# FFN passes on integer grids: the rounding done by ScalarE's conversion to integers, and one DVE grid made two quads ahead

**Trace summary.** How to read it: one execution, slowest core, us unless ns; L and a number is a source line. 1 busy time by engine, 2 the same in 40 slices (tenths; PEclk the granted TensorE clock), 3 DMA queues, 4 the chain that set the end, 5 groups by cost and what they waited for, 6 DMA issues and landing times. The chain is left out here.

```text
span 1583.2 us, 28105 instructions
## 1 busy us (share of the span) xinstructions
PE 1182.9 (75%) x8831; PEld 774.7 (49%) x8831; DVE 1112.0 (70%) x5293; ACT 816.7 (52%) x1675; POOL 446.8 (28%) x625
## 2 busy tenths in 40 slices
PE   1878999999985576647494777778777737599974
PEld 0456666666655232212392554545545527466653
DVE  2487666666679467989755999999999950266535
ACT  1455555555542238857553555454555524377751
POOL 0022232323222000000005444443434320167760
PEclk9999999999997798879797676675666757699997
DMA  7000000000000800000000000000000304011100
GB/s 195 17 21 13 14 25 13 25 13 25 14 14 1 106 0 0 0 0 0 1 0 10 11 17 16 11 21 11 20 12 18 80 11 82 24 39 46 47 28 11
DMA packets 69977, 40.09 MB, mean 25 GB/s; under 512 B 38666, under 2 KB 62676, under 8 KB 69844
## 3 DMA queue, kind: packets, MB, share of 16 engines
q1 hardware_dynamic: 68276, 35.32, 9.9%
q10 hardware_dynamic: 1568, 3.18, 0.6%
HBM read 26.73 MB, written 11.76 MB: 24 GB/s over the span
## 5 line engine op out<-in xcount | busy, mean ns | idle before, releaser
L1672 DVE MATCH_REPLACE8 at_rest<-at_m,at_rest 128x64 f32<-128x64 f32 x768 | 150.4, 208 | 0.0
L833 DVE TENSOR_TENSOR at_sd<-at_s,at_mk 128x512 f32<-128x512 f32 x64 | 44.1, 690 | 135.3 <-PE at_s L683 135.0
L782 POOL TENSOR_TENSOR at_pr<-at_sd,at_sm 128x512 f32<-128x512 f32 x64 | 67.0, 1047 | 190.5 <-DVE at_sm L844 190.5
L1384 PE MATMUL at_ring<-at_ht,g_m 128*96 128x512 f32 x128 | 106.8, 985 | 11.1 <-ACT at_ht L1456 11.1
L1670 DVE MAX8 at_m<-at_rest 128x8 f32<-128x64 f32 x768 | 106.2, 210 | 0.9
L1433 PE MATMUL at_f<-g_film,at_ut 97*128 97x256 f32 x128 | 63.5, 648 | 47.1 <-ACT at_ut L1495 47.1
L1398 PEld LDWEIGHTS at_s<-at_ctxt,at_qm 98*128 98x128 f32 x512 | 76.1, 230 | 33.0 <-issue 27.5
L1564 POOL TENSOR_TENSOR at_df<-at_so,at_rest 128x512 f32<-128x512 f32 x32 | 40.5, 1265 | 182.8 <-ACT at_rest L1477 182.8
L751 ACT COPY at_pts<-at_pt 128x512 f32<-128x512 f32 x64 | 37.5, 586 | 104.1 <-PE at_pt L691 104.1
L1039 PE MATMUL gate_p<-ffn_h_t,g_up_t 128*128 (+1 forms) x96 | 59.0, 765 | 36.0 <-DVE ffn_peak L1091 30.7
L1398 PE MATMUL at_s<-at_ctxt,at_qm 98*128 98x64 f32 x512 | 75.5, 311 | 12.3 <-ACT at_ctxt L1458 11.4
(11 more groups left out here) (309 smaller groups left out, 3186.1 us busy)
## 6 DMA issues: line engine op xcount, KB each, us to landing
at_ctxn<-in_ctx SPq DMA_DIRECT2D x32, 192.0 KB, 2.6
at_mk<-mask_rows SPq DMA_DIRECT2D x16, 256.0 KB, 3.6
skewed_taps<-g_taps_sb SPq DMA_DIRECT2D x1, 4096.0 KB, 32.5
mix_tb<-skewed_taps SPq DMA_DIRECT2D x16, 256.0 KB, 4.7
out<-g_x SPq DMA_DIRECT2D x16, 256.0 KB, 2.5
u_t<-at_ut ACTq DMA_DIRECT2D x16, 194.0 KB
mx_ut<-u_t SPq DMA_DIRECT2D x16, 194.0 KB
g_x<-in_x SPq DMA_DIRECT2D x2, 512.0 KB, 6.0
```

The lines of the kernel that those rows point to most:

```text
L782: pool.tensor_tensor(pr[:, t % 2, :, :], sd[:, n % DEEP, :, :], sm[:, n % DEEP, :].unsqueeze(2).to_broadcast([P, 8, SEQ]), ALU.mult).then_ ...
L1384: last = pe.matmul(slot[0:C, :], g.m1[:, k - 1, :], ht[:, x.u, :], start=True, stop=True)
L1672: last = dve.match_replace(rest[:, x.par, k, :], m8[:, x.par, k, r, :], src[:, x.par, k, :], -3.0e38)
```

**Starting point.**

| | us |
|---|---|
| median of 3 runs | 1587.65 (1585.13 to 1589.8) |
| profiled execution, its own time | 1584.99 |
| profiled execution, span | 1583.2 |
| busy: PE / PEld | 1182.9 / 774.7 |
| busy: DVE / ACT / POOL | 1112.0 / 816.7 / 446.8 |

**Computes.**

```python
def _L0_ffn_ref(x, w_gate, w_up, w_down):
    def act_qdq(x):                       # ACT_BITS = 16: qmax = 32767
        scale = jnp.maximum(jnp.max(jnp.abs(x)) / qmax, 1e-12)
        return jnp.clip(jnp.round(x / scale), -qmax - 1.0, qmax) * scale
    def fixed_qdq_u16(x):
        scale = 1.0 / 65536.0
        return jnp.clip(jnp.round(x / scale), 0.0, 65535.0) * scale
...
    x = act_qdq(x)
    up = act_qdq(x @ lpbq_dequant(w_up).T)
    gate = act_qdq(x @ lpbq_dequant(w_gate).T)
    sig = fixed_qdq_u16(jax.nn.sigmoid(gate))
    gate = act_qdq(gate * sig)
    o = act_qdq(gate * up)
    return o @ lpbq_dequant(w_down).T
```

**Change tried.** In `gate_max` DVE makes the grid of quad q+2, no longer q+1, before the maximum of quad q. In `gate` the gate value is written by one ScalarE activation straight to int16 (it was two activations in f32); the sigmoid is rounded by a third ScalarE activation that writes int32 (it was a DVE operation), and DVE clips it within the product. The product is then in units of 1/65536, which `scale_dve` takes into the unit by its new argument. In `up` the two ScalarE activations write int16, and the DVE operation that subtracted `MAGIC` from `ut` is gone. `down` is as before. The memsets of the constants in `gate` and `up`, and the waits for them, are gone.

```diff
--- before.py
+++ after.py
@@ -21,6 +21,7 @@
 
 F32 = mybir.dt.float32
 I32 = mybir.dt.int32
+I16 = mybir.dt.int16
 U8 = mybir.dt.uint8
 ALU = mybir.AluOpType
 ACT = mybir.ActivationFunctionType
@@ -934,13 +935,13 @@
 H_IN, H_UP, H_GATE, H_GATED, H_OUT = range(5)
 
 
-def scale_dve(dve, st, f, kinds, peak_ready, top_ready, unit_of=(), row=0):
+def scale_dve(dve, st, f, kinds, peak_ready, top_ready, unit_of=(), row=0, grid=1.0):
 
 
     n = len(kinds)
     dve.tensor_reduce(f.top[:, 0:n], f.peak[:, row:row + n, :], X, ALU.max).then_inc(peak_ready, 1)
     k = slice(kinds[0], kinds[0] + n)
-    st.then(dve.memset(f.unit[:, k], 1.0))
+    st.then(dve.memset(f.unit[:, k], grid))
     for other in unit_of:
         st.then(dve.tensor_tensor(f.unit[:, k], f.unit[:, k], f.scale[:, other:other + 1], ALU.mult))
     dve.wait_ge(top_ready, 1)
@@ -1002,13 +1003,14 @@
 
             def body(j, u):
                 q = 2 * j + u
-                if not (isinstance(q, int) and q == QUADS - 1):
-                    grid(q + 1)
+                if not (isinstance(q, int) and q >= QUADS - 2):
+                    grid(q + 2)
                 dve.wait_ge(kept, q + 1)
                 dve.tensor_reduce(f.peak[:, 0, bass.ds(q, 1)], f.act_piece(q), XY, ALU.max,
                                   apply_absolute_value=True).then_inc(peaked, 1)
             scale_dve(dve, st, f, [H_IN], in_peak, in_top)
             grid(0)
+            grid(1)
             over_pairs(dve, body)
             dve.wait_ge(peaked, QUADS)
             scale_dve(dve, st, f, [H_GATE], peak_ready, top_ready)
@@ -1020,14 +1022,15 @@
     f = g.f
     with ExitStack() as stack:
         m = Memory(nc, stack, "gate")
-        made, shifted, gridded, sig_ready, rounded, gated, up_peaked, peaked, peak_ready, top_ready, dve_st = (
-            m.sem(n) for n in ("made", "shifted", "gridded", "sig_ready", "rounded", "gated", "up_peaked", "peaked",
-                               "peak_ready", "top_ready", "dve_st"))
+        made, gridded, sig_ready, rounded, gated, up_peaked, peaked, peak_ready, top_ready = (
+            m.sem(n) for n in ("made", "gridded", "sig_ready", "rounded", "gated", "up_peaked", "peaked",
+                               "peak_ready", "top_ready"))
+        dve_st = m.sem("dve_st")
         up_peak_ready, up_top_ready = m.sem("up_peak_ready"), m.sem("up_top_ready")
         group = [m.ps(f"p{i}", (P, IC, 512)) for i in range(2)]
-        gt = m.sb("gt", (P, 2, IC, QN))
-        sg = m.sb("sg", (P, 2, IC, QN))
-        magic = m.sb("magic", (P, 2))
+        gt = m.sb("gt", (P, 2, IC, QN), I16)
+        sg = m.sb("sg", (P, IC, QN))
+        sq = m.sb("sq", (P, 2, IC, QN), I32)
         block = stack.enter_context(nc.Block())
 
         @block.tensor
@@ -1042,28 +1045,22 @@
 
         @block.scalar
         def _(act):
-            def shift(j, u):
+            def grid(j, u):
                 q = 2 * j + u
                 wait(act, gated, q - 1)
-                act.activation(gt[:, u, :, :], f.act_piece(q), ACT.Identity, scale=f.inv[:, H_GATE:H_GATE + 1],
-                               bias=magic[:, 0:1]).then_inc(shifted, 1)
-
-            def grid(j, u):
-
-                act.wait_ge(shifted, 2 * j + u + 1)
-                act.activation(gt[:, u, :, :], gt[:, u, :, :], ACT.Identity, bias=magic[:, 1:2]).then_inc(gridded, 1)
+                act.activation(gt[:, u, :, :], f.act_piece(q), ACT.Identity,
+                               scale=f.inv[:, H_GATE:H_GATE + 1]).then_inc(gridded, 1)
 
             def body(j, u):
                 q = 2 * j + u
-                more = not (isinstance(q, int) and q == QUADS - 1)
                 act.wait_ge(gridded, q + 1)
-                act.activation(sg[:, u, :, :], gt[:, u, :, :], ACT.Sigmoid,
+                wait(act, rounded, q)
+                act.activation(sg[:, :, :], gt[:, u, :, :], ACT.Sigmoid,
                                scale=f.scale[:, H_GATE:H_GATE + 1]).then_inc(sig_ready, 1)
-                if more:
-                    shift(j + u, 1 - u)
+                if not (isinstance(q, int) and q == QUADS - 1):
                     grid(j + u, 1 - u)
-            act.wait_ge(dve_st, 2)
-            shift(0, 0)
+                act.wait_ge(sig_ready, q + 1)
+                act.activation(sq[:, u, :, :], sg[:, :, :], ACT.Identity, scale=65536.0).then_inc(rounded, 1)
             grid(0, 0)
             over_pairs(act, body)
 
@@ -1083,26 +1080,20 @@
 
             def body(j, u):
                 q = 2 * j + u
-                dve.wait_ge(sig_ready, q + 1)
-                s = sg[:, u, :, :]
-
-                dve.tensor_scalar(s, s, 65535.0 / 65536, 192.0, ALU.min, ALU.add).then_inc(rounded, 1)
                 dve.wait_ge(made, q + 1)
                 dve.tensor_reduce(f.peak[:, 0, bass.ds(q, 1)], group[u][:, :, :], XY, ALU.max,
                                   apply_absolute_value=True).then_inc(up_peaked, 1)
                 dve.wait_ge(rounded, q + 1)
-                dve.scalar_tensor_tensor(out=f.act_piece(q), in0=s, scalar=192.0, in1=gt[:, u, :, :],
-                                         op0=ALU.subtract, op1=ALU.mult).then_inc(gated, 1)
+                dve.scalar_tensor_tensor(out=f.act_piece(q), in0=sq[:, u, :, :], scalar=65535.0, in1=gt[:, u, :, :],
+                                         op0=ALU.min, op1=ALU.mult).then_inc(gated, 1)
                 if not (isinstance(q, int) and q == 0):
                     peak(q - 1)
-            st.then(dve.memset(magic[:, 0:1], MAGIC))
-            st.then(dve.memset(magic[:, 1:2], -MAGIC))
             over_pairs(dve, body)
             peak(QUADS - 1)
             dve.wait_ge(peaked, QUADS)
             dve.wait_ge(up_peaked, QUADS)
             scale_dve(dve, st, f, [H_UP], up_peak_ready, up_top_ready)
-            scale_dve(dve, st, f, [H_GATED], peak_ready, top_ready, unit_of=(H_GATE,), row=1)
+            scale_dve(dve, st, f, [H_GATED], peak_ready, top_ready, unit_of=(H_GATE,), row=1, grid=1.0 / 65536)
 
 
 def up(nc, a, g):
@@ -1110,13 +1101,12 @@
     f = g.f
     with ExitStack() as stack:
         m = Memory(nc, stack, "up")
-        made, shifted, again, gridded, multiplied, peaked, peak_ready, top_ready, dve_st = (
-            m.sem(n) for n in ("made", "shifted", "again", "gridded", "multiplied", "peaked", "peak_ready", "top_ready",
+        made, shifted, again, multiplied, peaked, peak_ready, top_ready, dve_st = (
+            m.sem(n) for n in ("made", "shifted", "again", "multiplied", "peaked", "peak_ready", "top_ready",
                                "dve_st"))
         group = [m.ps(f"p{i}", (P, IC, 512)) for i in range(2)]
-        ut = m.sb("ut", (P, 2, IC, QN))
-        gt = m.sb("gt", (P, 2, IC, QN))
-        magic = m.sb("magic", (P, 1))
+        ut = m.sb("ut", (P, 2, IC, QN), I16)
+        gt = m.sb("gt", (P, 2, IC, QN), I16)
         block = stack.enter_context(nc.Block())
 
         @block.tensor
@@ -1134,12 +1124,9 @@
             def body(j, u):
                 q = 2 * j + u
                 wait(act, multiplied, q - 1)
-                act.activation(gt[:, u, :, :], f.act_piece(q), ACT.Identity, scale=f.inv[:, H_GATED:H_GATED + 1],
-                               bias=magic[:, 0:1]).then_inc(again, 1)
+                act.activation(gt[:, u, :, :], f.act_piece(q), ACT.Identity, scale=f.inv[:, H_GATED:H_GATED + 1]).then_inc(again, 1)
                 act.wait_ge(made, q + 1)
-                act.activation(ut[:, u, :, :], group[u][:, :, :], ACT.Identity, scale=f.inv[:, H_UP:H_UP + 1],
-                               bias=magic[:, 0:1]).then_inc(shifted, 1)
-            act.wait_ge(dve_st, 1)
+                act.activation(ut[:, u, :, :], group[u][:, :, :], ACT.Identity, scale=f.inv[:, H_UP:H_UP + 1]).then_inc(shifted, 1)
             over_pairs(act, body)
 
         @block.gpsimd
@@ -1157,16 +1144,11 @@
 
             def body(j, u):
                 q = 2 * j + u
-                gv, uv = gt[:, u, :, :], ut[:, u, :, :]
+                dve.wait_ge(again, q + 1)
                 dve.wait_ge(shifted, q + 1)
-                dve.tensor_scalar(uv, uv, MAGIC, None, ALU.subtract).then_inc(gridded, 1)
+                dve.tensor_tensor(f.act_piece(q), gt[:, u, :, :], ut[:, u, :, :], ALU.mult).then_inc(multiplied, 1)
                 if not (isinstance(q, int) and q == 0):
                     peak(q - 1)
-                dve.wait_ge(again, q + 1)
-                dve.wait_ge(gridded, q + 1)
-                dve.scalar_tensor_tensor(out=f.act_piece(q), in0=gv, scalar=MAGIC, in1=uv,
-                                         op0=ALU.subtract, op1=ALU.mult).then_inc(multiplied, 1)
-            st.then(dve.memset(magic[:, :], MAGIC))
             over_pairs(dve, body)
             peak(QUADS - 1)
             dve.wait_ge(peaked, QUADS)
```

**After the run.** Change in run time: -3.0%.

| | before | after |
|---|---|---|
| median, us | 1586.39 (1584.79 to 1589.8, 4 runs) | 1539.49 (1536.87 to 1543.68, 4 runs) |
| span of the profiled execution, us | 1583.2 | 1536.1 |
| granted clock of PE over the span | 0.83 | 0.833 |

The changed kernel takes 0.9704 of the time before, with a 95% interval of 0.9674 to 0.9734: 46.9 us less.

What follows compares the result with a forecast made beforehand. Three FFN passes were each bound separately: gate_max by PE, gate by a chain through ACT, up by DVE and ACT. Gains 14 + 10 + 12 + 1 = 37 us gave 1550 us, range 1537 to 1566.

Steps and rivals of the forecast that it cites:

- the three mechanisms: New limits a quad: gate_max by PE about 2.8 us, gate by an ACT chain about 5.2, up by DVE and ACT about 3.4.
- three large terms: Gains forecast for the three FFN passes: 14 us in gate_max, 10 us in gate, 12 us in up.
- The lead in `gate_max`: In gate_max, two quads of lead let PE set about 2.8 us a quad, not 3.74: 14 us less.
- a closed chain: In gate_max before: grid, matmul, copy, maximum with one quad of lead, 7.48 us for two quads, DVE idle every second quad.
- The clock there: In gate_max, as in up, PE at 1.2 GHz in some quads was to take a little back; no separate size given.
- The gate: In gate, the rounding leaves DVE, whose period was 5.86 us; gain 0.65 x 16 = 10 us, not the full 14.
- a chain through ACT: In gate: product, next grid, rounding, product, 1.75 + 1.67 + 1.6 us and some 0.2 of hand-overs, about 5.2 us.
- the constants' memsets: At the heads of the passes, claimed to give about 1 us.
- The up pass: In up, without DVE's subtraction a quad goes from 4.19 to about 3.4 us: 0.8 x 16 = 12 us.
- small loss to the slow clock: In up, PE at 1.2 GHz in some quads, six matmuls taking about twice as long, was to take a little back.
- The rival, integers at half the rate: DVE products in gate and up each cost 1.75 us more, 56 us, about 1606 us; chance of slower 0.05.

**Why the prediction was right, and which sizes it missed.**

The main cause: the kernel got 46.9 us faster (1539.5 us, 0.9704 of before, 0.9674 to 0.9734) because each of three passes lost what limited it. In `gate_max` DVE's grids, made two quads ahead, let the matmuls run without a pause, which took 19.3 us off the pass; in `gate` and in `up` DVE, which had no idle time, lost one operation of 0.87 us a quad, as ACT now rounds by writing integers, which took off 13.7 and 12.3 us. These are 45.3 of the 47.1 us by which the span fell. Each of the three changes, put into the kernel before by itself, shortened its own pass by as much (19.3, 13.7 and 12.8 us) and left the others within about 1 us of where they were. The prediction said 1550 us, a gain of 37, with a range of 1537 to 1566: the direction and the three mechanisms held, and two of its three large terms were too small, so that the time lies near the low end of the range.

**The lead in `gate_max`, forecast 14 us, measured 19.3: the mechanism right, the term mis-sized.** The prediction took the pass for a closed chain (grid, matmuls, copy, maximum) with one quad of lead, 7.48 us for two quads. With the maximum cut to a third of its columns and the lead left at one quad, two quads took 6.41 us, which is 7.48 less the 1.07 us cut from one maximum: DVE's time enters the chain, but DVE was waiting all the same. With the lead alone put into the kernel before, the matmuls ran without a pause and the stretch from the pass's first matmul to the next pass's fell from 68.7 to 49.4 us. Two numbers were off. The new period was set at 2.8 us, from 5.41 us for twelve matmuls with a margin; in the unbroken row of the changed kernel thirty-four matmuls take 14.76 us, so the 22 further ones add 9.35 us, 2.55 for six, and the pass repeats every 2.58 us, with DVE and PE both full. And the old period was read from one undisturbed pair, 3.74 us a quad, where the mean over the pass, from the first maximum at 538.0 us to the last at 595.9, was 57.9 / 15 = 3.86; after, it is 38.6 / 15 = 2.57.

**The clock there: forecast as a small loss, measured as a gain of about 3.3 us.** Before, some matmuls of the pass ran at the lower clock (1.2 GHz), up to 1222 ns each against 592: two of the eight rows of twelve took 7.11 us instead of 5.41, and the pairs of quads with them 9.11 and 9.17 us instead of 7.48. After, the row of matmuls without pauses ran at the higher clock from its second quad on. PE's busy time in the stretch fell from 49.4 to 44.1 us for the same 96 matmuls, in the whole change and with the lead alone. The mean granted clock of the stretch hardly moved (0.90 and 0.91) and doesn't show this; the rows do. So the prediction had the sign of this term wrong here: about 3.3 of the 19.3 us are slow matmuls that went with the pauses.

**The gate, forecast 10 us, measured 13.7: the chain was there, but its links were mis-sized.** The prediction had DVE's three remaining operations at 5.0 us a quad and a chain through ACT (product, next grid, rounding, product) at 5.2, and took the chain for the limit. Measured, DVE sets the pass at 5.00 us without a gap, and the chain lies just below. With the maximum of the up projection cut to a third, DVE had 1.07 us less to do and the period went only from 5.00 to 4.98 us, so the chain is real and takes 4.98. It is shorter than forecast because the rounding takes 1.47 us, not 1.6, because the grid activation no longer reads a bias tile and takes 1.57 us, not 1.67, and because an activation starts about 0.1 us before the one ahead has ended by the profile (grid at 624.83, rounding at 626.31, 1.48 us apart); the hand-overs were 0.1 us longer than the 0.2 forecast. From the first product to the last the pass took 74.7 us where it took 86.8, 12.1 less. The other 1.7 us lie at its head: the first product comes 7.3 us after the first matmul, not 9.1. Before, three activations and then DVE's rounding and maximum stood ahead of it; after, four activations do, and the maximum is taken meanwhile. The prediction had 1 us for the constants' memsets at the heads of both passes; of the 1.7 us they are 0.3 (the first activation started 0.25 us behind the first matmul, and starts with it now), and in `up` they gave nothing, as the first copy waits for the matmuls there.

**The up pass, forecast 12 us, measured 12.3: right, with small errors that cancel.** A quad fell from 4.19 to 3.33 us, 0.86 and not the forecast 0.8, and 0.8 x 16 is 12.8, which the prediction put down as 12. DVE's busy time in the pass fell by 14.1 us. But 1.8 us came back as waiting: in the changed kernel the first quad's matmuls ran at the lower clock for longer (5.5 us to the first copy out, against 4.4 before), so DVE waited 7.1 us from the first matmul to its first operation, against 6.1, and then 1.13 us more for the second quad, against 0.18. This is the small loss to the slow clock that was forecast.

**The rival, integers at half the rate, +56 us: fell.** DVE's product of an int32 and an int16 tile took 1.75 us, like the f32 product before, and the kernel with the same tiles in f32 has every stretch within 0.2 us. The trace before already had a hint, although the prediction says that it has no integer operand: a DVE CAST of 128x64 uint8 took 196 ns, and a TENSOR_SCALAR of 128x64 f32 194 to 196 ns. That was neither int16 nor int32, and small, so it didn't settle the question.

Two sentences of the Trainium skill bear on these durations. The Trainium skill, page "ScalarE: Activation LUTs" (section "What ACT_TABLE_LOAD costs"), has an activation with constant scale and bias at 186 ns + 0.833 ns per element, about 93 ns more for each one-value-per-partition operand, and an overlap of about 93 ns back to back. By these figures of the page 1536 elements take 1466, 1559 and 1652 ns with none, one and two such operands, an estimate; the rows show 1467, 1574 and 1667, so here the first operand cost 107 ns and the second 93. The Trainium skill, page "VectorE: DVE Perf Modes" (section "What auto-detection actually checks"), says that a doubled rate for 16-bit data wants every tensor of the operation to be 16-bit. The product in `up` reads two int16 tiles and writes f32, and the rows agree with 1.75 us, the same as in f32.

**What to carry to other kernels.**

When an engine makes the input of a pass and also consumes its output, look for idle time on it that comes back every second piece: there a second piece of lead can be worth more than a cut in work (19.3 us here, against 11.9 for a maximum a third as long). Where an operation is moved from a full engine to one with room, count the chain through the second engine before the gain; here it closed at 4.98 us beside a work of 5.00, and a further cut of 1.07 us a quad in DVE's work took only 1.5 us off a pass of 90.6. Read the period of a row of matmuls from starts in an unbroken row (2.58 us for six, where a broken row of twelve suggested 2.7), and the old period as the mean over the whole pass.

**What the runs showed of the hardware.**

An activation that rounds to int16 or int32 takes the same time as one that writes f32 (1574 and 1575 ns, 1467 and 1467 ns). What does cost is an operand with one value per partition: 128x1536 without one 1467 ns, with a scale 1574 ns, with a scale and a bias 1664 to 1667 ns. DVE's product of an int32 and an int16 tile into f32 took 1752 ns, of two int16 tiles into f32 1750 ns, of two f32 tiles 1742 to 1755 ns.
